# Attention over a graph of nodes: context turned in 32x32 squares on VectorE, maxima in pairs, GpSimd splitting alone

**Trace summary.** The page is one execution under the profiler, slowest core; times in us unless marked ns, Lnnn a source line. Parts: engine busy times, 40 slices in busy tenths (PEclk is TensorE's granted clock), DMA queues, the critical chain, the costliest instruction groups (busy, mean ns, idle before and its releaser), DMA issues.

```text
span 1026.7 us, 25244 instructions
## 1 busy us (share of the span) xinstructions
PE 939.0 (91%) x8241; PEld 646.2 (63%) x8241; DVE 829.0 (81%) x1963; ACT 711.7 (69%) x1566; POOL 424.8 (41%) x829
## 2 busy tenths in 40 slices
PE   5798579999999999999999999999999999999930
PEld 2344447777777777777777777777777777776520
DVE  6997378888888888888888888888888888888576
ACT  4265447777777777777777777777777777777755
POOL 7360244444444444444444444444444444443145
PEclk9898699999999999999999999999999999999975
DMA  7000398777777777777777777777777777776002
GB/s 210 17 0 1 81 291 223 215 207 216 213 211 212 213 219 216 208 215 214 212 211 212 217 207 215 214 212 212 211 217 217 212 207 209 223 213 191 3 1 82
DMA packets 226062, 186.89 MB, mean 182 GB/s; under 512 B 18298, under 2 KB 204302, under 8 KB 225934
## 3 DMA queue, kind: packets, MB, share of 16 engines
q1 hardware_dynamic: 221038, 184.10, 63.2%
q10 hardware_dynamic: 4896, 1.18, 0.5%
HBM read 93.87 MB, written 90.18 MB: 179 GB/s over the span
## 4 chain that ended last, share of the span: by engine, by line
PE 81%; DVE 3%; ACT 2%; POOL 1%; DMA 1%; issue 1%; SPq 0%; ACTq 0%; POOLq 0%
PE bank_c L702 19%; PE bank_a L678 18%; PE bank_b L690 16%; PE bank_j L655 4%; PE bank_j L723 4%; PE bank_j L657 4%; PE bank_j L665 4%; PE bank_j L660 4%; PE bank_j L730 4%; PE bank_j L727 2%; PE bank_j L711 2%; ACT node L187 1%; DVE neg_max L830 1%; POOL nb_inv L172 1%; DMA qs<-max_rows 0%
## 5 line engine op out<-in xcount | busy, mean ns | idle before, releaser
L830 DVE TENSOR_REDUCE neg_max<-bank_a 128x2 f32<-128x512 f32 x768 | 524.0, 685 | 88.7 <-PE bank_a L678 82.2
L770 ACT ACTIVATE probs<-bank_b 128x512 f32<-128x512 f32 x768 | 457.5, 597 | 170.2 <-PE bank_b L690 169.1
L678 PE MATMUL bank_a<-ks,qs 112*128 112x256 bf16 x1536 | 296.7, 274 | 8.0 <-DMA qs<-parts_scratch 4.2
L690 PE MATMUL bank_b<-qs,ks 115*128 115x256 bf16 x1536 | 293.3, 272 | 2.0 <-DMA qs<-max_rows 1.0
L678 PEld LDWEIGHTS bank_a<-ks,qs 112*128 112x128 bf16 x1536 | 133.2, 98 | 147.0 <-DVE neg_max L830 44.8
L702 PE MATMUL bank_c<-probs,values 128*32 128x256 f32 x3072 | 205.6, 385 | 0.3 <-ACT probs L770 0.3
L889 POOL TENSOR_TENSOR q_parts<-q_rest,zeros 128x256 bf16<-128x256 f32 x96 | 70.0, 729 | 250.2 <-DVE q_rest L844 250.2
L690 PEld LDWEIGHTS bank_b<-qs,ks 115*128 115x128 bf16 x1536 | 148.4, 97 | 25.6 <-ACT probs L770 3.3
L889 POOL TENSOR_TENSOR k_parts<-k_rest,zeros 128x256 bf16<-128x256 f32 x96 | 69.9, 728 | 200.7 <-DVE k_rest L841 200.7
L702 PEld LDWEIGHTS bank_c<-probs,values 128*32 128x32 f32 x3072 | 80.2, 109 | 56.5 <-issue 17.2
L841 DVE SCALAR_TENSOR_TENSOR k_rest<-bank_j,b_k,k_parts 128x256 f32<-128x256 f32 x96 | 46.5, 484 | 58.8 <-ACT k_parts L779 58.8
(11 more groups left out here) (140 smaller groups left out, 1104.7 us busy)
## 6 DMA issues: line engine op xcount, KB each, us to landing
ks<-parts_scratch SPq DMA_DIRECT2D x96, 448.0 KB, 3.8
qs<-parts_scratch SPq DMA_DIRECT2D x96, 448.0 KB, 3.8
parts_scratch<-k_parts SPq DMA_DIRECT2D x192, 192.0 KB, 2.6
parts_scratch<-q_parts SPq DMA_DIRECT2D x192, 192.0 KB, 2.5
parts_scratch<-k_parts SPq DMA_DIRECT2D x96, 64.0 KB, 2.1
parts_scratch<-q_parts SPq DMA_DIRECT2D x96, 64.0 KB, 2.5
x<-in_L_attn_u SPq DMA_DIRECT2D x8, 256.0 KB, 5.8
out<-node SPq DMA_DIRECT2D x8, 256.0 KB, 2.4
```

The costliest lines, as they stand in the source:

```text
L678: ins = nc.tensor.matmul(bank_a[h % 2][:, t * SEQ:(t + 1) * SEQ], q_[0:STACK, h, t * P:(t + 1) * P], k_[0:STACK, h, :], start=True, stop=True)
L690: ins = nc.tensor.matmul(bank_b[h % 2][:, t * SEQ:(t + 1) * SEQ], k_[:, h, t * P:(t + 1) * P], q_[:, h, :], start=True, stop=True)
L770: nc.scalar.activation(probs[:, h, :], bank_b[h % 2][:, :], ACT.Exp).then_inc(exp_done, 1)
L830: nc.vector.tensor_reduce(neg_max[u % 2][:, h * TILES:(h + 1) * TILES], bank_a[h % 2][:, :].rearrange("p (t k) -> p t k", t=TILES), axis=A ...
```

**Starting point.**

| what | value |
|---|---|
| time, median of 3 (range) | 1028.12 us (1027.92 to 1028.68) |
| profiled execution: time, span | 1028.5 us, 1026.7 us |
| mean granted TensorE clock | 0.964 of full |
| busy: TensorE, VectorE, ScalarE, GpSimd | 939.0, 829.0, 711.7, 424.8 us |
| one step (L702's first half, 500.62 to 509.36 us) | 8.74 us |
| TensorE, start to next start: first turn L723, second turn L727 | 0.43 us (507.30 to 507.73), 0.31 us (509.05 to 509.36, of it 0.1 or so idle) |
| GpSimd, splitting one unit's maxima (502.82 to 503.94) | 1.12 us |
| GpSimd waiting for VectorE's q and k remainders | 250.2 and 200.7 us |
| ScalarE waiting for second scores L690 | 169.1 us |
| VectorE waiting for first scores L678 | 82.2 us |
| TensorE's weight loads of L678 waiting for VectorE's maxima | 44.8 us |
| TensorE's share of the chain that ended last | 81% |

**Reference program.**

```python
x = x + layernorm(long_convolution(layernorm(x)) + skip)   # x: 16 x 256 x 128, stage one
nodes = {-1: layernorm(x)}
for c in range(6):                                         # six nodes, 16 sequences each: 96 units
    q = ew[c, 0] * (nodes[in_q] @ We[eq] + be[eq])
    k = ew[c, 1] * (nodes[in_k] @ We[ek] + be[ek])
    v = ew[c, 2] * (nodes[in_v] @ We[ev] + be[ev])
    # 8 heads of width 16 over 256 positions
    qh, kh, vh = heads(q @ Wq[c]), heads(k @ Wk[c]), heads(v @ Wv[c])
    attn = softmax(einsum('bqhd,bkhd->bhqk', qh, kh) / sqrt(16))
    ctx = einsum('bhqk,bkhd->bqhd', attn, vh)
    nodes[c] = act_w[c] * (ctx @ Wo[c]) + q
x = x + layernorm(layernorm(nodes[5]) * ln_g + ln_b)
```

**Modification.**

- The context is turned on VectorE in squares of 32 by 32, straight from its bank, divided, and turned back the same way; TensorE's two turns (six instructions a step) and ScalarE's two copies go. The heads are taken in the order 0, 2, 4, 6, 1, 3, 5, 7 so that the second turn puts the rows right.
- VectorE reduces two heads at once: one instruction where their banks are neighbours, two where the pair wraps around. First scores have three banks, small jobs two.
- ScalarE evicts q and k whole (fp32) and the values; GpSimd makes all three parts, with four operations in a row for each where there were two.
- The values' bias is sent through Wo in the preparation and added with the residual, which moves to the next step, so that there is one step more.

Left out below are declarations, the semaphores' names, and the last norms, which are moved to the same moments as before.

```diff
+HEAD = [2 * (i % HALF) + i // HALF for i in range(HEADS)]
+V_LAG, A_LAG, M_LAG, B_LAG, E_LAG, N_LAG = 1, 3, 4, 5, 6, 7
+LAST_STEP = UNITS - 1 + N_LAG
+LAST_OUTPUT = UNITS - 1 + E_LAG
+A_BANKS, J_BANKS = 3, 2
...
+                    if r == ROUNDS - 2:
+                        dve.wait_ge(bias_written, 1)
+                        nc.vector.tensor_copy(b_k[:, :], fold_in[:, 0:NODES]).then_inc(bias_ready, 1)
+                        nc.vector.tensor_copy(b_v[:, :], fold_in[:, NODES:2 * NODES]).then_inc(bias_ready, 1)
...
+            nc.vector.tensor_copy(b_o[:, :], fold_out[:, 0:NODES]).then_inc(bias_ready, 1)
...
+                    for n in range(NODES):
+                        for j in range(2):
+                            last = nc.tensor.matmul(fold_in[:, j * NODES + n:j * NODES + n + 1], w_kv[:, 2 * n + j, :],
+                                                    b_kv[:, 2 * n + j:2 * n + j + 1], start=True, stop=True)
...
+
+                    pe.wait_ge(bias_ready, 2)
...
                     for n in range(NODES):
-                        nc.tensor.matmul(fold_out[:, 2 * D + n:2 * D + n + 1], w_kv[:, 2 * n, :], b_kv[:, 2 * n:2 * n + 1], start=True, stop=True)
+                        last = nc.tensor.matmul(fold_out[:, n:n + 1], w_o[:, n, :], b_v[:, n:n + 1], start=True, stop=True)
                     last.then_inc(bias_written, 1)
...
-        bank_a = [ps(f"bank_a{i}", [P, 512]) for i in range(2)]
+        bank_a = ps("bank_a", [P, A_BANKS, TILES, SEQ])
...
-        bank_j = [ps(f"bank_j{i}", [P, 512]) for i in range(3)]
-
-
-        JOBS = {"q": 0, "k": 0, "m": M_LAG, "v": V_LAG, "t1": E_LAG, "qh": 0, "t2": E_LAG, "o": E_LAG}
+        bank_j = [ps(f"bank_j{i}", [P, 512]) for i in range(J_BANKS)]
...
@@ -672,11 +680,12 @@
                 for job in ("qh", "k"):
                     pe.wait_ge(stacked[job][u % SLOTS], 16 * (u // SLOTS + 1))
             n = HEADS * u + h
-            if n >= 2:
-                pe.wait_ge(a_drained, n - 1)
+            if n >= A_BANKS:
+                pe.wait_ge(a_drained, (n - A_BANKS) // 2 + 1)
+            head = HEAD[h]
             for t in range(TILES):
-                ins = nc.tensor.matmul(bank_a[h % 2][:, t * SEQ:(t + 1) * SEQ], q_[0:STACK, h, t * P:(t + 1) * P],
-                                       k_[0:STACK, h, :], start=True, stop=True)
+                ins = nc.tensor.matmul(bank_a[:, n % A_BANKS, t, :], q_[0:STACK, head, t * P:(t + 1) * P],
+                                       k_[0:STACK, head, :], start=True, stop=True)
             ins.then_inc(a_written, 1)
 
         def pe_shifted(pe, u, h):
@@ -687,20 +696,20 @@
             if n >= 2:
                 pe.wait_ge(exp_done, n - 1)
             for t in range(TILES):
-                ins = nc.tensor.matmul(bank_b[h % 2][:, t * SEQ:(t + 1) * SEQ], k_[:, h, t * P:(t + 1) * P], q_[:, h, :],
+                ins = nc.tensor.matmul(bank_b[h % 2][:, t * SEQ:(t + 1) * SEQ], k_[:, HEAD[h], t * P:(t + 1) * P], q_[:, HEAD[h], :],
                                        start=True, stop=True)
             ins.then_inc(b_written, 1)
 
         def pe_values(pe, u, half):
             if half == 0 and u >= 1:
-                pe.wait_ge(ctx_drained, u)
+                pe.wait_ge(ctx_turned, u)
             pe.wait_ge(drained["v"], u + 1)
             pe.wait_ge(exp_done, HEADS * u + HALF * (half + 1))
             for t in range(TILES):
                 for j in range(HALF):
                     h = HALF * half + j
                     ins = nc.tensor.matmul(bank_c[32 * j:32 * j + 32, half * SEQ:(half + 1) * SEQ],
-                                           values[u % SLOTS][:, t, h, :], probs[:, h, t * SEQ:(t + 1) * SEQ],
+                                           values[u % SLOTS][:, t, HEAD[h], :], probs[:, h, t * SEQ:(t + 1) * SEQ],
                                            start=(t == 0), stop=(t == TILES - 1), skip_group_check=True)
             ins.then_inc(pv_done, 1)
 
@@ -711,24 +720,11 @@
             nc.tensor.transpose(bank_of("m", u).bitcast(BF16)[0:SHIFT * HEADS * TILES, 0:P],
                                 max_parts[:, :, :].rearrange("p s m -> p (s m)"), ident16[:, :]).then_inc(written["m"], 1)
 
-        def pe_context(pe, job, s):
+        def pe_output(pe, s):
             u = s - E_LAG
-            bank_free(pe, job, s)
-            b = bank_of(job, u)
-            if job == "t1":
-                pe.wait_ge(ctx_drained, u + 1)
-                for t in range(TILES):
-                    for half in range(2):
-                        n = 2 * t + half
-                        ins = nc.tensor.transpose(b[:, n * P:(n + 1) * P], ctx_t[:, half, t * P:(t + 1) * P], ident[:, :])
-            elif job == "t2":
-                pe.wait_ge(drained["t1"], u + 1)
-                for t in range(TILES):
-                    ins = nc.tensor.transpose(b[:, t * P:(t + 1) * P], ctx_n[:, t].rearrange("p h e -> p (h e)"), ident[:, :])
-            else:
-                pe.wait_ge(drained["t2"], u + 1)
-                ins = nc.tensor.matmul(b[:, 0:SEQ], w_o[:, u // BATCH, :], ctx_nt[:, :], start=True, stop=True)
-            ins.then_inc(written[job], 1)
+            bank_free(pe, "o", s)
+            pe.wait_ge(ctx_ready, u + 1)
+            nc.tensor.matmul(bank_of("o", u)[:, 0:SEQ], w_o[:, u // BATCH, :], ctx_nt[:, :], start=True, stop=True).then_inc(written["o"], 1)
 
         def pe_step(pe, s):
             p, w, a, m, b, e = s, s - V_LAG, s - A_LAG, s - M_LAG, s - B_LAG, s - E_LAG
...
 
 
@@ -769,17 +761,23 @@
                 act.wait_ge(pv_done, 2 * u + h // HALF - 1)
             nc.scalar.activation(probs[:, h, :], bank_b[h % 2][:, :], ACT.Exp).then_inc(exp_done, 1)
 
-        def act_hi(act, job, u):
+        def act_evict(act, job, u):
             act.wait_ge(written[job], u + 1)
-            if u >= 2:
-                saved_wait(act, job, u - 2)
-            src = bank_of(job, u)[:, 0:SEQ]
-            dst = parts[job][u % 2][:, 0, :]
+            if u >= 1:
+                act.wait_ge(lo_ready[job], u)
+            src, dst = bank_of(job, u)[:, 0:SEQ], rest[job][:, :]
             if job == "k":
                 ins = nc.scalar.activation(dst, src, ACT.Identity, bias=b_k[:, u // BATCH:u // BATCH + 1])
             else:
                 ins = nc.scalar.activation(dst, src, ACT.Copy)
-            ins.then_inc(hi_ready[job], 1)
+            ins.then_inc(drained[job], 1)
+
+        def act_values(act, u):
+            act.wait_ge(written["v"], u + 1)
+            if u >= SLOTS:
+                act.wait_ge(pv_done, 2 * (u - SLOTS) + 2)
+            nc.scalar.copy(values[u % SLOTS][:, :, :, 0:DH], bank_of("v", u)[:, 0:SEQ].rearrange("p (t h e) -> p t h e", t=TILES, h=HEADS)
+                           ).then_inc(drained["v"], 1)
 
         def act_shift_rows(act, u):
             act.wait_ge(written["m"], u + 1)
...
@@ -793,19 +791,9 @@
             act.dma_start(dst.rearrange("s h (t q) -> s (h t) q", t=TILES), max_rows[:, :]).then_inc(max_stacked, 16)
 
         def act_step(act, s):
-            p, m, b, e = s, s - M_LAG, s - B_LAG, s - E_LAG
+            p, w, m, b = s, s - V_LAG, s - M_LAG, s - B_LAG
             for h in range(HEADS):
                 act_last(act, (s, h))
-                if h == 3 and exists(e):
-                    act.wait_ge(pv_done, 2 * e + 2)
-                    if e >= 1:
-                        act.wait_ge(written["t1"], e)
-                    nc.scalar.copy(ctx_t[:, :, :].rearrange("p a q -> p (a q)"), bank_c[:, :]).then_inc(ctx_drained, 1)
-                if h == 7 and exists(e):
-                    act.wait_ge(written["t2"], e + 1)
-                    if e >= 1:
-                        act.wait_ge(written["o"], e)
-                    nc.scalar.copy(ctx_nt[:, :], bank_of("t2", e)[:, 0:SEQ]).then_inc(drained["t2"], 1)
                 if exists(b):
                     act_exp(act, b, h)
                 if h == 0 and exists(p):
@@ -813,91 +801,100 @@
                     nc.scalar.activation(at(p // BATCH, p), bank_of("q", p)[:, 0:SEQ], ACT.Identity,
                                          bias=b_q[:, p // BATCH:p // BATCH + 1]).then_inc(drained["q"], 1)
                 if h == 1 and exists(p):
-                    act_hi(act, "k", p)
+                    act_evict(act, "k", p)
                 if h == 2 and exists(m):
                     act_shift_rows(act, m)
                 if h == 3 and exists(m):
                     send_shift_rows(act, m)
+                if h == 4 and exists(w):
+                    act_values(act, w)
                 if h == 5 and exists(p):
-                    act_hi(act, "qh", p)
+                    act_evict(act, "qh", p)
 
 
 
         def dve_max(dve, u, h):
-            dve.wait_ge(a_written, HEADS * u + h + 1)
+
+            n = HEADS * u + h
+            dve.wait_ge(a_written, n + 2)
             if h == 0 and u >= 2:
                 dve.wait_ge(max_ready, u - 1)
```

(168 more changed lines are left out.)

16 lines of the change are left out of this document (2 added, 14 removed).

**Estimate beforehand.** TensorE bounds the kernel at 8.74 us a step; after the change a latency loop through GpSimd takes about 8.85, 0.1 more, over ninety-odd steps 5 to 10 us: 1034 us, range 1000 to 1056.

**Outcome.** The kernel now needs 2.1% more time.

The changed kernel took 1049.72 us (median of 4 runs, 1048.21 to 1052.15) against 1028.34 before: ratio 1.021, 95% interval 1.0189 to 1.0232. It is slower, as forecast, but by 21 us where 6 were named; 1056 was the upper end of the range and 1034 the likeliest time.

The account below looks back on a forecast made before the run.

Parts of the forecast that it names:

- GpSimd's four operations: GpSimd making all parts of q and k: 2 x 0.73 + 2 x 0.67 us plus gaps of 0.08, about 3.05 us.
- what the turns are worth: TensorE without its two turns: about 8.05 us a step alone instead of 8.74, some 65 us less in all.
- the paired reduction: VectorE's maxima of two heads: 1.22 us estimated, 1.4 where the banks wrap, against 0.685 for a single one.
- the predicted loop: From the maxima's turn (L711) through paired reduction, sixth head's scores, ScalarE's eviction and GpSimd back: 8.81 us, about 8.85 on average.
- neither sums to a bound: VectorE falls to about 7.3 us a step and ScalarE to about 6.7, so neither was taken to bound the kernel.
- less a little from the preparation: Before the steps, the preparation drops six copies, taking a little off the 5 to 10 us loss.

**Why the prediction was right in its direction and wrong in its size.**

**The main cause.** The changed kernel is slower since TensorE, which before went from instruction to instruction with hardly a wait, now waits twice in each step for VectorE: 0.39 us at the sixth head's scores, for the paired maxima that free their bank, and 0.37 at the output projection, for the context's chain on VectorE; the projection itself takes 0.07 longer there. (These are means over 60 steps, from start to start.) With small pieces that is 0.87 us. It eats the 0.68 us that the two turns, TensorE's transpositions of the context, gave (from 8.74 us to the 8.07 that TensorE's list takes without a wait) and 0.19 more: a step went from 8.743 to 8.936 us. With each head's maximum reduced by itself again, both waits went, but GpSimd's four operations on each of q and k then left TensorE idle for 0.61 us at the maxima's turn, and the kernel took 1033.62 us. With that, and q's first part written by ScalarE, which cuts GpSimd's chain for q to three operations, it took 975.88 us, 5.1% under the kernel before, with a last 0.07 us a step of waiting for GpSimd. So the gain of the turns is real, and it was turned into waits by the two other parts of the change, the pairing and GpSimd's longer chain. The second alone hides all of it (8.758 us a step), the first alone most: with the pairs kept and GpSimd's chain for q cut to three operations, the steps that waited for nothing but the pair took 8.56 to 8.62 us.

**Right: what the turns are worth.** 8.05 us a step was named as TensorE's own need without them; its terms, 0.43 and 0.21 off 8.74, make 8.10. Measured were 8.136 with the pairing undone and GpSimd's chain cut, 8.07 without the wait left there.

**Wrong: the loop that sets the step.** The prediction closed one loop, from the maxima's turn over the fourth head's scores, the paired reduction, the sixth head's scores, ScalarE's eviction and GpSimd's splits back to that turn, and summed it to 8.81 us, 8.85 on average (8.88 by its own terms, 0.2 more in every third unit; the third unit took 0.06 more). That sum was good: with the output projection moved behind 0.44 us of other work, the kernel took 1038.48 us at 8.798 us a step, and in every step TensorE took the maxima's turn 0.146 us after GpSimd's last part. So the direction was not luck: the predicted loop alone makes the kernel 10 us slower than before. But a longer loop stood above it, 8.936 us: from the fourth head's scores through VectorE's pair, turn, reciprocals, second pair, division and turn back to the output projection, and through TensorE to the next unit's fourth scores. In the changed kernel GpSimd was done 0.265 us before the turn, so some 0.12 in time.

**The step that failed** is the one by which VectorE's list, at 7.3 us a step, is no bound ("neither sums to a bound"). An engine with time to spare as a sum still set the step as a chain: it can't start before the fourth head's scores, and from there over the context turned back to the output projection it is 0.43 + 4.45 + 0.14 us, while TensorE, with the pairing undone and GpSimd's chain cut, is there after 4.20 us. The prediction put VectorE's turns, its reciprocals and its division on no path at all.

**A term left out: the division beside GpSimd.** The prediction has no term for it; before the change it took 0.42 us. It took 0.70 to 0.77 in all but one of the steps in the middle, beside GpSimd's work on q, and 0.41 to 0.42 in the last steps of the same trace, where GpSimd rests; on the loop of 8.936 us this is some 0.3 us. When GpSimd was made to wait for it (with q's first part on ScalarE), it took 411 ns in every unit and the kernel 1032.15 us. The Trainium skill, "SBUF — State Buffer", section "Who interferes with whom", says that a VectorE instruction with two inputs in SBUF shares a port with GpSimd's reads, and that whichever starts second blocks. The traces agree on the order: with GpSimd first the division takes 0.75 us, with the division first GpSimd's operation takes 0.91 in place of 0.67. As to the size, that loss of 0.24 us is less than the 0.38 for which the division still ran, by 0.14. The division's own losses fall short by 0.13: it lost 0.51 us where 0.64 of GpSimd's operation were left (q's first part on ScalarE), and 0.30 where 0.43 were left (the changed kernel). Why they fall short is open.

**Also right:** the paired reduction (1.20 us measured, 1.22 estimated; 1.22 to 1.29 where 1.4 was estimated) and GpSimd's four operations (0.67 to 0.735 each). **Also wrong:** "less a little from the preparation": the first unit's maxima came 1.4 us later than before, and the loss outside the steps was 1.6 us.

**GpSimd's chain for q cut, the pairs kept.** With q's first part on ScalarE alone the kernel took 1032.38 us, and nearly the same, 1032.15, with GpSimd made to wait for the division as well; the reasons differ. In the first, two of three steps took 8.56 and 8.62 us, with the division 0.03 us ahead of GpSimd, and the third 9.12, with GpSimd 0.03 ahead and a division of 0.92 us. In the second no division was slow, but GpSimd, put off behind it, was late at each turn of the maxima, and the loop through VectorE's division and GpSimd took 8.73 us. What isn't settled is why the projection itself takes 0.07 us longer in these two runs and in the changed kernel.

**What to carry to other kernels.**

When work moves off the bounding engine, look for every place where that engine now waits for the one that took it, and add up each loop from there to the same instruction of the next round. Here one through VectorE took 8.94 us, one through GpSimd 8.80, and TensorE with its wait for the pairs some 8.6; putting one thing right alone gave 11 to 17 us, two together 74. Batching two small reductions saved less than 0.1 us on an engine that has time to spare, and delays the release of the buffer for which the busy engine waits; batch only where the release has slack. A step that fits by its sums of busy time may still be too long as a chain.

**What the runs showed of the hardware that was not expected.**

- VectorE's division with both inputs in SBUF (128 x 256, fp32) takes 411 ns alone and 746 ns on average when GpSimd reads SBUF at the time, and 0.92 us when GpSimd started 0.03 us ahead of it; GpSimd's first operation on q, 735 ns in the changed kernel, took 0.85 us where the division had started first (single maxima).
- VectorE's turn in squares of 32 by 32 took 706 ns for 128 x 512 fp32 from its bank and 445 ns for 128 x 256 from SBUF, against 0.43 and 0.21 us of TensorE's time for what it replaced.
- One reduction over 128 x 1024 in two banks took 1199 ns, two over 128 x 512 took 1.22 to 1.29 us between them: the pairing saves VectorE less than 0.1 us.
